# Folding the first attention's output projection into the second attention's weights on chip

### What is the reference?

```python
def attention_1(x, ...):            # "aWq .. aWo", 16 heads of 32
    Q, K, V = x @ Wq.T + bq, x @ Wk.T + bk, x @ Wv.T + bv
    out = ...                       # per batch a dense softmax with a prior bias, or a sparse one over 32 keys
    return out @ Wo.T + bo          # the first output projection
def attention_2(x, ...):            # "bWq .. bWo", with relative positions
    Q, K, V = x @ Wq.T + bq, x @ Wk.T + bk, x @ Wv.T + bv
    ...
    return out @ Wo.T + bo
x = x + attention_2(attention_1(x))          # x: 4 x 1024 x 512 float32
x = x + routed_ffn(adapter_layernorm(x))     # 8 experts, top 2
```

### What does the change do?

The output weights Wo are turned by 16 transposes on TensorE and split. Each of the three weights of the second attention is loaded and split, multiplied by Wo on chip (four groups of 12 matmuls each, through the same four banks), and the product is split again as the weight that the loop uses. The biases are folded too: the output bias times each weight, as 16 matmuls of one column each for q and k, and 4 matmuls of 512 columns for v, which gives a row that is added when v is evicted. The loop then runs three projections on each chunk, straight from x_hi and x_lo. The staging ring, the stores, the loads of x and all other stages are as before.

```diff
@@ -461,32 +461,44 @@
                 turn(B - 1, True)
 
 
-def projection_block(nc, io, tag, source, weights, biases, out, q_d, k_d, v_d):
...
-    stages = (["o"] if out else []) + ["q", "k", "v"]
+    stages = ["q", "k", "v"]
...
-        c_hi = m.sb("c_hi", [P, KT, CH], F32R)
-        c_lo = m.sb("c_lo", [P, KT, CH], F32R)
+        turned = [m.ps(f"turned{i}", [P, D]) for i in range(2)]
+        shift_cols, shift_row = m.ps("shift_cols", [P, 2, KT]), m.ps("shift_row", [P, D])
...
             @block.sync
             def _(sp):
-                for n, src in enumerate(biases):
-                    sp.dma_start(cols[:, n, :], src).then_inc(cols_loaded, 16)
-                for n, name in enumerate(stages):
-                    sp.wait_ge(w_lo_done, max(0, n - 1))
-                    sp.dma_start(w_in[n % 2][:, :, :], w_d[name].rearrange("(k p) n -> p k n", p=P))\
+                sp.dma_start(ident[:, :], io["ident"]).then_inc(ident_loaded, 16)
+                for n, src in enumerate([wo_d] + [w_d[name] for name in stages]):
+                    if n == 2:
+                        sp.wait_ge(wo_turned, KT)
+                        sp.sem_inc(passed)
+                    if n == 3:
+                        sp.wait_ge(in_lo_done, 1)
+                        sp.sem_inc(passed)
+                        sp.wait_ge(shifted, 1)
+                        sp.sem_inc(passed)
+                    sp.dma_start(w_in[n % 2][:, :, :], src.rearrange("(k p) n -> p k n", p=P))\
                         .then_inc(w_loaded[n % 2], 16)
+                    if n == 0:
+                        for c, col in enumerate(biases):
+                            sp.dma_start(cols[:, c, :], col).then_inc(cols_loaded, 16)
                 with sp.Fori(0, B) as b:
-                    for e, g in enumerate(exported):
-                        s, name, j = body[g]
-                        i = e % NST
+                    for g, (s, name, j) in enumerate(body):
+                        i = g % NST
                         sp.wait_ge(bank_free, b * GT + (NBANK + g + 1))
                         sp.sem_inc(passed)
                         if name == "v":
@@ -543,14 +561,29 @@
                                 sp.dma_start(d[a, b * NG + j, :, s * CH:(s + 1) * CH],
                                              st[i][:, :].bitcast(F32)).then_inc(stored[i], 16)
                 for i in range(NST):
-                    sp.wait_ge(stored[i], 32 * B * NEX // NST + ONE)
+                    sp.wait_ge(stored[i], 32 * B * GT // NST + ONE)
 
             @block.scalar
             def _(act):
+                for c in range(KT):
+                    act.wait_ge(wo_turned, c + 1)
+                    act.activation(wo_hi[:, c, :], turned[c % 2][:, :], ACT.Identity).then_inc(wo_hi_done, 1)
+
+                def split_weight(n):
+                    i = (n + 1) % 2
+                    act.wait_ge(w_loaded[i], 16 * ((n + 1) // 2 + 1))
+                    if n >= 2:
+                        act.wait_ge(fold_done, KT * (n - 1))
+                    act.activation(in_hi[n % 2][:, :, :], w_in[i][:, :, :], ACT.Identity).then_inc(in_hi_done, 1)
+
+                split_weight(0)
                 for n, name in enumerate(stages):
-                    act.wait_ge(w_loaded[n % 2], 16 * (n // 2 + 1))
-                    act.activation(w_hi[name][:, :, :], w_in[n % 2][:, :, :], ACT.Identity)\
-                        .then_inc(w_hi_done, 1)
+                    if n + 1 < len(stages):
+                        split_weight(n + 1)
+                    for j in range(KT):
+                        act.wait_ge(fold_done, KT * n + j + 1)
+                        act.activation(w_hi[name][:, j, :], bank[(KT * n + j) % NBANK][:, :], ACT.Identity)\
+                            .then_inc(fold_hi_done, 1)
                 act.wait_ge(cols_loaded, 16 * len(biases))
 
                 def split(b, s):
@@ -560,6 +593,7 @@
                         act.activation(x_hi[s][:, k, :], x_in[s][:, k, :], ACT.Identity,
                                        bias=cols[:, 0, k:k + 1]).then_inc(x_hi_done, 1)
 
+                act.wait_ge(shift_taken, 2)
                 with act.Fori(0, B) as b:
                     split(b, 0)
                     for g, (s, name, j) in enumerate(body):
@@ -567,24 +601,40 @@
                             split(b, 1)
                         if name == "v":
                             continue
-                        if name != "o":
-                            e = exported.index(g)
-
-                            act.wait_ge(stored[e % NST], b * (32 * NEX // NST) + (32 * (e // NST) + ONE))
-                            dst = st_hi[e % NST][:, :]
-                        else:
-                            dst = c_hi[:, j, :]
+                        act.wait_ge(stored[g % NST], b * (32 * GT // NST) + (32 * (g // NST) + ONE))
                         act.wait_ge(group_done, b * GT + (g + 1))
-                        act.activation(dst, bank[g % NBANK][:, :], ACT.Identity,
-                                       bias=cols[:, bias_col[name], j:j + 1]).then_inc(hi_done, 1)
+                        act.activation(st_hi[g % NST][:, :], bank[g % NBANK][:, :], ACT.Identity,
+                                       bias=folded[:, bias_col[name], j:j + 1]).then_inc(hi_done, 1)
 
             @block.vector
             def _(dve):
+                dve.wait_ge(cols_loaded, 16 * len(biases))
+                dve.tensor_copy(shift[:, :, :], cols[:, 1, :].rearrange("p (k a) -> p k a", a=1)
+                                .to_broadcast([P, KT, P])).then_inc(shift_ready, 1)
+                for c in range(KT):
+                    dve.wait_ge(wo_hi_done, c + 1)
+                    dve.tensor_tensor(wo_lo[:, c, :], turned[c % 2][:, :], wo_hi[:, c, :].bitcast(F32), ALU.subtract)\
+                        .then_inc(wo_lo_done, 1)
+
+                def split_weight(n):
+                    dve.wait_ge(in_hi_done, n + 1)
+                    dve.tensor_tensor(in_lo[n % 2][:, :, :], w_in[(n + 1) % 2][:, :, :],
+                                      in_hi[n % 2][:, :, :].bitcast(F32), ALU.subtract).then_inc(in_lo_done, 1)
+
+                split_weight(0)
                 for n, name in enumerate(stages):
-                    dve.wait_ge(w_hi_done, n + 1)
-                    dve.tensor_tensor(w_lo[name][:, :, :], w_in[n % 2][:, :, :],
-                                      w_hi[name][:, :, :].bitcast(F32), ALU.subtract).then_inc(w_lo_done, 1)
-                dve.wait_ge(cols_loaded, 16 * len(biases))
+                    if n + 1 < len(stages):
+                        split_weight(n + 1)
+                    for j in range(KT):
+                        f = KT * n + j
+                        dve.wait_ge(fold_hi_done, f + 1)
+                        dve.tensor_tensor(w_lo[name][:, j, :], bank[f % NBANK][:, :],
+                                          w_hi[name][:, j, :].bitcast(F32), ALU.subtract).then_inc(fold_free, 1)
+                dve.wait_ge(shifted, len(stages))
+                dve.tensor_tensor(folded[:, :, :], shift_cols[:, :, :], cols[:, 2:4, :], ALU.add)\
+                    .then_inc(shift_taken, 1)
+                dve.tensor_copy(v_row[:, :], shift_row[:, :]).then_inc(shift_taken, 1)
+                dve.wait_ge(shift_taken, 2)
                 dve.sem_inc(bank_free, NBANK)
 
                 def split(b, s):
@@ -603,37 +653,73 @@
                             split(b, 1)
                         src = bank[g % NBANK][:, :]
                         if name == "v":
-                            e = exported.index(g)
-                            dve.wait_ge(stored[e % NST], b * (32 * NEX // NST) + (32 * (e // NST) + ONE))
+                            dve.wait_ge(stored[g % NST], b * (32 * GT // NST) + (32 * (g // NST) + ONE))
                             dve.wait_ge(group_done, b * GT + (g + 1))
-                            dve.tensor_copy(st_v[e % NST][:, :], src).then_inc(bank_free, 1)
+                            dve.tensor_tensor(st_v[g % NST][:, :], src, v_row[:, :], ALU.add).then_inc(bank_free, 1)
                             continue
-                        if name == "o":
-                            hi, lo = c_hi[:, j, :], c_lo[:, j, :]
-                        else:
-                            e = exported.index(g)
-                            hi, lo = st_hi[e % NST][:, :], st_lo[e % NST][:, :]
                         dve.wait_ge(hi_done, b * NHI + (with_hi.index(g) + 1))
-                        dve.scalar_tensor_tensor(out=lo, in0=src, scalar=cols[:, bias_col[name], j:j + 1],
-                                                 in1=hi.bitcast(F32), op0=ALU.add, op1=ALU.subtract)\
+                        dve.scalar_tensor_tensor(out=st_lo[g % NST][:, :], in0=src,
+                                                 scalar=folded[:, bias_col[name], j:j + 1],
```

(88 more changed lines are left out.)

### What did one profiled run look like?

One profiled execution on the slowest core, in us unless ns is written; L12 is line 12 of the kernel. 1 busy time (PEld: TensorE's weight loads), 2 busy tenths in 40 slices (PEclk: granted clock), 3 DMA queues, 4 the chain that ended last, 5 costly groups with the idle time before them and its releaser, 6 DMA issues. The chain is left out here.

```text
span 4214.2 us, 105752 instructions
## 1 busy us (share of the span) xinstructions
PE 3810.7 (90%) x33868; PEld 2863.2 (68%) x33868; DVE 2984.8 (71%) x5619; ACT 2564.0 (61%) x4634; POOL 961.9 (23%) x1390
## 2 busy tenths in 40 slices
PE   8999799999999969996999999999999996885995
PEld 4666677777777747774666666666666665764784
DVE  6654798998999953223888788878888885776234
ACT  3343687887888842222777777777777774443231
POOL 2223000000000000002444444444444441000245
PEclk9999899999999989997999999999999998996998
DMA  4445654564646423435999999999999995433469
GB/s 165 169 169 182 170 157 128 147 158 120 158 129 157 121 92 129 137 116 166 322 325 330 326 306 319 328 312 311 322 326 332 327 327 176 135 128 116 154 218 337
DMA packets 383878, 900.44 MB, mean 214 GB/s; under 512 B 68850, under 2 KB 138226, under 8 KB 383218
## 3 DMA queue, kind: packets, MB, share of 16 engines
q1 hardware_dynamic: 309970, 593.37, 43.6%
q0 software_dynamic: 71648, 297.32, 22.6%
q10 hardware_dynamic: 1728, 3.15, 0.2%
HBM read 503.99 MB, written 389.60 MB: 212 GB/s over the span
## 5 line engine op out<-in xcount | busy, mean ns | idle before, releaser
L1392 DVE CUSTOM_DVE_ANT_0 ab_scores<-ab_scores,ab_added 128x1024 f32<-128x1024 f32 x512 | 629.8, 1230 | 266.7 <-PE ab_scores L1472 212.5
L862 DVE CUSTOM_DVE_ANT_0 aa_scores<-aa_scores,aa_added 128x1024 f32<-128x1024 f32 x512 | 629.1, 1229 | 108.1 <-PE aa_scores L925 103.8
L829 ACT ACTIVATE aa_prob<-aa_scores,aa_negmax 128x1024 f32<-128x1024 f32 x512 | 570.6, 1114 | 146.2 <-DVE aa_negmax L862 139.1
L1329 ACT ACTIVATE ab_prob<-ab_scores,ab_negmax 128x1024 f32<-128x1024 f32 x512 | 570.7, 1115 | 121.1 <-DVE ab_negmax L1392 113.2
L1452 PE MATMUL ab_bank<-ab_ident,ab_prob 128*128 128x128 f32 x4096 | 624.0, 275 | 11.2 <-DVE ab_u_sb L1379 2.2
L1452 PEld LDWEIGHTS ab_bank<-ab_ident,ab_prob 128*128 128x128 f32 x4096 | 502.2, 141 | 133.1 <-DVE ab_u_sb L1379 33.2
L1460 PE MATMUL ab_bank<-ab_r,ab_q 128*128 128x384 f32 (+2 forms) x1152 | 520.3, 461 | 78.9 <-DVE ab_r L1361 22.6
L936 PE MATMUL aa_bank<-aa_ident,aa_prob 128*128 128x128 f32 x4096 | 534.2, 274 | 0.8 <-DVE aa_probT L879 0.8
L936 PEld LDWEIGHTS aa_bank<-aa_ident,aa_prob 128*128 128x128 f32 x4096 | 480.7, 141 | 72.0 <-issue 1.8
L1177 POOL DMA_DIRECT2D ab_added<-position_scores x512 | 274.5, 536 | 712.5 <-DMA position_scores<-ab_u_sb 538.6
L925 PE MATMUL aa_scores<-aa_k,aa_q 128*128 128x512 f32 x1024 | 372.9, 445 | 43.1 <-DMA aa_ident<-in_ident 16.7
(11 more groups left out here) (272 smaller groups left out, 6379.8 us busy)
## 6 DMA issues: line engine op xcount, KB each, us to landing
position_scores<-ab_u_sb SPq DMA_DIRECT2D x512, 132.0 KB, 5.7
aa_added<-prior_bias SPq DMA_DIRECT2D x128, 512.0 KB, 3.7
ab_added<-position_scores POOLq DMA_DIRECT2D x128, 512.0 KB, 7.9
position_scores<-ab_u_sb SPq DMA_DIRECT2D x512, 116.0 KB, 4.6
ab_added<-position_scores POOLq DMA_DIRECT2D x128, 448.0 KB, 6.0
position_scores<-ab_u_sb SPq DMA_DIRECT2D x512, 100.0 KB, 4.1
ab_added<-position_scores POOLq DMA_DIRECT2D x128, 384.0 KB, 5.4
position_scores<-ab_u_sb SPq DMA_DIRECT2D x512, 84.0 KB, 3.6
```

Source lines behind the costliest of these rows:

```text
L829: act.activation(prob[u % NP][:, :], scores[u % 2][:, :], ACT.Exp, bias=negmax[:, u % 4:u % 4 + 1], scale=-1.0, accum_out=den[:, tt % 2, h ...
L862: dve.tensor_tensor_reduce(out=dst[:, :], in0=dst[:, :], in1=added[tt % NADD][:, :], scale=-SCALE, scalar=3e38, op0=ALU.add, op1=ALU.min, ...
L1329: act.activation(prob[u % NP][:, :], scores[u % 2][:, :], ACT.Exp, bias=negmax[:, u % 4:u % 4 + 1], scale=-1.0, accum_out=den[:, tt % 2, h ...
L1392: dve.tensor_tensor_reduce(out=dst[:, :], in0=dst[:, :], in1=added[u % NADD][:, :], scale=-SCALE, scalar=3e38, op0=ALU.add, op1=ALU.min, a ...
```

### How long did it take before?

| | |
|---|---|
| median of 3 runs (lowest to highest) | 4216.19 us (4215.41 to 4219.17) |
| the profiled execution / its span | 4216.03 us / 4214.2 us |
| TensorE busy, whole span | 3810.7 us, 90% |
| VectorE / ScalarE busy, whole span | 2984.8 us, 71% / 2564.0 us, 61% |
| stage pb, 1515.0 to 1553.4 us: TensorE busy, granted clock | 1.41 us, 0.57 |
| stage pb, 1604.4 to 1908.5 us: TensorE / VectorE / ScalarE busy, granted clock | 283.01 / 88.51 / 65.99 of 304.10 us, 0.97 |
| the same stretch: DMA share, rate | 0.34, 118 GB/s |

### Faster or slower?

Faster: a run takes 1.3% less time than it did.

The changed kernel took 4160.61 us (median of four runs, 4153.1 to 4167.38), the kernel before 4217.51 us beside it. The ratio is 0.9865, interval 0.9845 to 0.9885: 57 us faster, between 49 and 65 us. In four further runs it took 4157.46 us (4157.27 to 4159.11) against 4214.79 us, ratio 0.9869 [0.9852, 0.9885], again 57 us. The profiled execution took 4153.1 us with a span of 4151.3 us, 63 us less than the span before.

What follows compares the result with a forecast made beforehand. TensorE was taken to bound the second projection stage, the only one changed. The loop loses 104 us (88 + 16) and 38 us are added ahead of it: -66 us, so 4150 us, range 4136 to 4170.

Steps and rivals of the forecast that it cites:

- Eight projections of 11 us, 88 us: Second projection stage's loop: the output projection leaves each of eight chunks, 8 x 11 = 88 us off TensorE's path.
- Eight waits of 2 us for the split output projection, 16 us: Same loop: q no longer waits in each chunk for the last output tile's eviction and split, 16 us removed.
- a refilling of the pipeline: Same loop: allowance that raised the 13.1 us of recorded waits to 2 us each, 16 us.
- The wait for the split of x at later turns stays: Start of each later loop turn: the 3.5 us wait for the x split is unchanged.
- The folding adds 35 us ahead of the loop and a second slow start 3 us, 38 us together: Ahead of the loop's first matmul: loop starts near 1588 us, 35 us later, plus about 3 us of slow matmuls.
- the bias matmuls: Ahead of the loop, between the folds: 7 us added.
- the second slow start: First matmuls after an idle stretch start 0.43 us apart instead of 0.23; a second such start adds about 3 us.
- The end of the stage: Between folding and loop: last eviction and the split of x, now behind the folding, 6.5 us.
- the transposes and first splits: Ahead of the loop, from the landing of the output weights: 10 us added.
- the assumed 1531.8 us: Ahead of the loop: time the output weights had landed before the change, from which the added work was counted.
- The folding is set by TensorE, not by loads and splits: Ahead of the loop: 144 folding matmuls, estimated from their 0.23 us spacing, add 33 us.
- The way to slower, stores that hold the ring of four staging buffers: Loop: q, k, v stores hold the buffers, chunks keep 49 us, only 38 us added, 4254 us; slower 0.03.

### Why was the prediction right?

The main cause of the gain is TensorE work taken out of a loop that TensorE bounds. Each of eight chunks had four projections of 48 matmuls, one matmul every 0.23 us; now it has three. With the output projection still computed but neither read nor waited for, the kernel took 4202.35 us against 4214.79 us; with the projection left out too and nothing folded, 4109.2 us. In the traces of these runs the loop went from 390.3 us to 372.2 us and then to 285.6 us. So the removed wait is worth 18 us by the loops, some 15 us by the pauses themselves (12 us in the medians), and the removed work 87 us. The folding gives 40 us of this back ahead of the loop, and 63 us remain in the two traces, 57 us in the medians. A second trace of the changed kernel ends 57 us earlier than before: in it the last v projection of the stage starts 64.9 us earlier, and the time from there to the end is 2278.4 us against 2270.3 us. So what this execution falls short arises behind the loop, almost all of it in stages that the change leaves alone; whether by chance or through the change was not tried.

- **Eight projections of 11 us, 88 us: right.** Measured 86.6 us, as the difference of the two loops without the wait.
- **Eight waits of 2 us for the split output projection, 16 us: right.** The table of waits gave 13.1 us in all; the rest was put down to a refilling of the pipeline that no row showed. By the starts of the matmuls each pause costs 1.9 us, 15 us in all. The table counts from the end that the profile gives the last matmul, 0.39 us behind its start, while the next would have started after 0.23 us. The loop became 18.1 us shorter when the dependence alone was dropped; about 2.6 us of that, an estimate, is the luck of fewer matmuls at the slow clock (28 for 41).
- **The wait for the split of x at later turns stays: right,** 10.5 us in both traces.
- **The folding adds 35 us ahead of the loop and a second slow start 3 us, 38 us together: right in sum (40 us), wrong in its parts, which partly cancel by luck.** Reckoned from the landing of the output weights, 56.5 us and 3 us, 59.5 us, were forecast and 65.5 us measured. The term that was mis-sized most is the bias matmuls: 7 us were set down, 13.3 us measured. They would have taken 10.0 us at 2.4 GHz, an estimate that takes the 3.5 us of the k bias for the q bias too. The q bias took 6.8 us, as TensorE's granted clock was 0.50, the 1.2 GHz level, from the landing of the weights, behind 11 us of waiting for them, to 1548.3 us. With the eleven matmuls of the first fold that ran at this level, 2.3 us, the second slow start cost 5.6 us and not 3 us. The end of the stage took 8.0 us for 6.5, the transposes and first splits 8.6 us for 10. That is 6.0 us over the forecast in all, and 3.7 us came back: the output weights landed at 1528.1 us and not at the assumed 1531.8 us. Their load is now issued 1.2 us ahead of the loads of x, and was issued 0.2 us behind them. That the order of issue is the cause was not tried.
- **The folding is set by TensorE, not by loads and splits: right, but for 4.7 us of waits for them.** With a quarter of the folding matmuls the kernel took 4131.36 us against 4157.46 us. In the traces the stretch from the landing of the output weights to the loop went from 65.5 to 43.5 us, 22.0 us of the 24.5 us that the 108 matmuls left out take at 0.227 us; the rest was lost to a slower clock in the k bias and the second fold. The end of the stage, from the last fold to the loop, is 8.0 us in both.
- **The way to slower, stores that hold the ring of four staging buffers, did not happen.** The loop's rate rose from 123 to 167 GB/s, and neither TensorE nor ScalarE, which fills staging buffers, shows a wait for a store.

The Trainium skill, page "TensorE: Matmul & The Clock Gate", Part 1, says that the throttled clock is the default state and that activity of TensorE releases it, with the two levels 1.2 and 2.4 GHz. The trace agrees in the levels: 0.50 in the windows behind an idle stretch, 1.00 from 1548.3 to 1585.8 us, and 0.50 again at the start of the loop, behind a wait of 7.8 us. The matmuls there start 0.43 us apart, and 0.23 us apart later. From 1536.7 to 1543.4 us TensorE is recorded as busy throughout, with the one-column matmuls of the q bias, and the clock stays at 0.50; it rose at 1548.3 us, behind eleven matmuls of 512 columns.

### What carries over to other kernels?

Two linear maps with nothing between them can be one: the price is a product of weights, once, and the gain a projection for every chunk, so the number of chunks decides (here 87 + 18 us against 40 us). The price is paid almost in full where the folding stands alone ahead of a loop that waits for it (22.0 us came back of the 24.5 us of matmuls left out), and more dearly where it begins on a TensorE that has just been idle. Split such a gain into the work and the wait by a version that keeps the work and drops only the dependence.

### What did the runs show of the hardware that was not expected?

- A float32 product of one column costs as much as an fp32r product of 512. The 16 one-column bias matmuls for k, recorded as 32, took 3.5 us at 2.4 GHz, 0.22 us a product or 0.11 us a record; an fp32r matmul of 512 columns starts every 0.23 us. At 1.2 GHz the same 16 took 6.8 us.
- The Trainium skill, page "TensorE: Matmul & The Clock Gate", section "LDWEIGHTS (loading the stationary operand)", puts a weight load at its number of columns over 1.2, in ns. For 128 columns that is 107 ns, an estimate by the page. The spacing of the one-column records agrees at 2.4 GHz, 3.48 us over 32 records, 109 ns; at 1.2 GHz it is 6.81 us over 32, 213 ns, twice the page's figure. That the load sets this spacing is not shown, as no run takes it apart from the product.
- Behind a wait of 7.8 us the clock was lost: the loop of the changed kernel starts with 13 matmuls 0.43 us apart, although TensorE had run at 1.00 for 37.5 us before. Behind each of the three waits of 3.5 us in its later turns, too, 7 to 14 matmuls start 0.43 us apart, at once or up to 0.8 us later.
- The clock also fell without a wait in the records: with three quarters of the folding left out, most of the second fold ran at 0.50 (1554.4 to 1558.8 us) behind 4.5 us of one-column matmuls, and the clock had been 1.00 ahead of these (1549.0 to 1550.0 us).
